# Graph attention: leaky scores formed by ScalarE and TensorE, neighbour lists ordered by one-hot products

## What was changed

In the first attention VectorE's leaky step goes. ScalarE makes `bend(t)`, a Relu of 0.8 times the score sum, into `tmp` or `hcT`. TensorE makes `straight(t)`, a row product for 0.2 times the row part, plus the mask, transposed by an identity in the same accumulation, in psA or psD. VectorE's `masked` then takes one difference of the two. The transposed mask in SBUF, TensorE's transposes and ScalarE's copies for it go. All eight passes of select tile 6, which stood before the second attention, move into the loop of the first one, beside those of tile 5. For the lists, VectorE marks positions as one-hots, TensorE multiplies them with the keys (`sort_lists`), and VectorE turns the result into `order`; GpSimd's scatter and the reload go.

```diff
@@ ScalarE @@
-            def move_maskT(g):
-                for t in range(T):
-                    act.wait_ge(maskT_ps, 8 * g + t + 1)
-                    nc.scalar.copy(maskT[:, :, t * P:(t + 1) * P], psDb[:, t % 2]).then_inc(maskT_sb, 1)
+            def bend(g, t):
+                if t >= 2:
+                    act.wait_ge(score_ready, 16 * g + t - 1)
+                nc.scalar.activation((tmp, hcT)[t % 2][:, :], psC[:, :], ACT.Relu, bias=colneg[:, t:t + 1]).then_inc(bend_sb, 1)
...
                 projections(g, 0)
+                act.wait_ge(scores_sb, 2 * g + 1)
+                act.sem_inc(act_turn, 1)
+                bend(g, 0)
+                bend(g, 1)
                 for t in range(T):
                     softmax(g, 0, t)
+                    if t + 2 < T:
+                        bend(g, t + 2)
                     if t >= 1:
                         scale_rows(g, t - 1)
                 scale_rows(g, T - 1)
@@ VectorE @@
+            def mark(placed_at):
+                dve.wait_ge(dve_step, placed_at)
+                for t in range(T):
+                    last = V.tensor_scalar(onehot[:, t, :], countdown[:, :], position[:, t:t + 1], None, ALU.is_equal)
+                last.then_inc(onehot_ready, 1)
+            def list_nodes(g, q):
+                dve.wait_ge(lists_ps, g + 1)
+                V.tensor_scalar(order[q][:, :, :], sorted_keys, -1.0, float(N), ALU.mult, ALU.add).then_inc(lists_ready, 1)
...
+                if layer == 0:
+                    dve.wait_ge(bend_sb, 8 * g + t + 1)
+                    dve.sem_inc(dve_turn, 1)
+                    dve.wait_ge(line_ps, 8 * g + t + 1)
+                    dve.sem_inc(dve_turn, 1)
+                    V.tensor_tensor_reduce(out=score[:, t % 2, :], in0=(tmp, hcT)[t % 2][:, :], in1=(psA, psD)[t % 2][:, :],
+                                           scale=-1.0, scalar=3e38, op0=ALU.add, op1=ALU.min,
+                                           accum_out=negmax[:, t:t + 1]).then_inc(score_ready, 1)
...
+            def attention1(g, q, ahead):
+                if ahead:
+                    select_pass(g + 2, q, 5, 0)
+                    select_pass(g + 2, q, 6, 0)
+                for t in range(T):
+                    masked(g, 0, t)
+                    if ahead:
+                        select_pass(g + 2, q, 5, t + 1)
+                        select_pass(g + 2, q, 6, t + 1)
+                    if t >= 1:
+                        invert_sum(g, t - 1)
...
-                if left >= 2:
-                    select(g + 2, q, (6,))
@@ TensorE @@
+            def straight(g, t):
+                line = (psA, psD)[t % 2]
+                if t == 0:
+                    pe.wait_ge(mask_ready, 3 * g + 1)
+                    pe.sem_inc(pe_turn, 1)
+                    pe.wait_ge(proj_sb, 2 * g + 1)
+                elif t == 1:
+                    pe.wait_ge(scores_sb, 2 * g + 1)
+                else:
+                    pe.wait_ge(score_ready, 16 * g + t - 1)
+                for h in range(2):
+                    nc.tensor.matmul(line[:, COLS[h]], score_w[:, 4, :], hT[:, COLS[h]], start=True, stop=False, skip_group_check=True)
+                for i in range(T):
+                    last = nc.tensor.matmul(line[:, i * P:(i + 1) * P], mask[:, i, t * P:(t + 1) * P], ident_bf[:, :],
+                                            start=False, stop=True, skip_group_check=True)
+                last.then_inc(line_ps, 1)
...
+            def sort_lists(g, q):
+                pe.wait_ge(onehot_ready, g + 1)
+                for s in range(T):
+                    for t in range(T):
+                        last = nc.tensor.matmul(sorted_keys[:, s, :], onehot[:, t, s * P:(s + 1) * P], top[q][:, t, 0:KINDS],
+                                                start=(t == 0), stop=(t == T - 1))
+                last.then_inc(lists_ps, 1)
...
                 project(g, 0)
+                straight(g, 0)
+                straight(g, 1)
                 for t in range(T):
                     pe.wait_ge(prob_sb, 16 * g + t + 1)
                     pe.wait_ge(gz_ready, 8 * g + t + 1)
                     for h in range(N // HALF):
                         cols = slice(h * HALF, (h + 1) * HALF)
                         last = nc.tensor.matmul(psB[:, cols], gz[:, t % 2, :], prob[:, t % 2, cols], start=(t == 0), stop=(t == T - 1))
                     last.then_inc(pv_done, 1)
+                    if t + 2 < T:
+                        straight(g, t + 2)
```

More of the change, by code:

```diff
@@ L56, in gnn_stack @@
         h0_rows = [nc.dram_tensor(f"h0_rows{q}", [N + 1, C], F32, kind="Internal").ap() for q in range(2)]
-        lists = nc.dram_tensor("lists", [N, KINDS], U32, kind="Internal").ap()
         agg_rows = nc.dram_tensor("agg_rows", [N, C], F32, kind="Internal").ap()
@@ L75, in gnn_stack @@
         att_cols = sb("att_cols", [P, 4], F32)
-        score_w = sb("score_w", [P, 4, P], F32)
+        score_w = sb("score_w", [P, 5, P], F32)
         conv_w = sb("conv_w", [P, 4, C], F32)
@@ L89, in gnn_stack @@
         key = sb("key", [P, 2, N], F16)
-        top = sb("top", [P, T, 8 * ROUNDS], F16)
-        idx = [sb(f"idx{q}", [P, T, KINDS], U32) for q in range(2)]
+        top = [sb(f"top{q}", [P, T, 8 * ROUNDS], F16) for q in range(2)]
+        node_key = sb("node_key", [P, T], F16)
         order = [sb(f"order{q}", [P, T, KINDS], U32) for q in range(2)]
@@ L96, in gnn_stack @@
         placed = sb("placed", [P, T], F32)
-        position = [sb(f"position{q}", [P, T], U32) for q in range(2)]
+        position = sb("position", [P, T], F32)
         gath = sb("gath", [P, GROWS * C], F32)
@@ L103, in gnn_stack @@
         mask = sb("mask", [P, T, N], BF16)
-        maskT = sb("maskT", [P, T, N], BF16)
+        onehot = sb("onehot", [P, T, N], F16)
         hn = sb("hn", [P, T, C], F32)
@@ L138, in gnn_stack @@
         psA, psB, psC, psD = [ctx.enter_context(nc.psum_tensor(n, [P, N], F32)) for n in ("psA", "psB", "psC", "psD")]
+        sorted_keys = psC[:, HALF:HALF + T * KINDS].rearrange("p (t c) -> p t c", t=T)
         counts = psC[:, 0:T * KINDS].rearrange("p (t c) -> p t c", t=T)
-        psDb = psD[:, :].bitcast(BF16).rearrange("p (h t i) -> p h t i", h=2, t=T)
         consts_ready = sem("consts_ready")
@@ L152, in gnn_stack @@
         dve_turn = sem("dve_turn")
+        act_turn = sem("act_turn")
         pe_turn = sem("pe_turn")
@@ L166, in gnn_stack @@
         rank_ps = sem("rank_ps")
-        position_ready = sem("position_ready")
-        listed = sem("listed")
-        lists_in = sem("lists_in")
+        onehot_ready = sem("onehot_ready")
+        lists_ps = sem("lists_ps")
+        lists_ready = sem("lists_ready")
         gathered = [sem(f"gathered{t}") for t in range(T)]
@@ L182, in gnn_stack @@
         mask_ready = sem("mask_ready")
-        maskT_ps = sem("maskT_ps")
-        maskT_sb = sem("maskT_sb")
+        bend_sb = sem("bend_sb")
+        line_ps = sem("line_ps")
         hn_ready = sem("hn_ready")
@@ L256, in load_kinds @@
                 sp.dma_start(kraw[:, t % 3, :], adj_v[g, t]).then_inc(kraw_in[t % 3], 16)
[L258 to L261, removed]
             def load_agg(g, first=False):
@@ L306, in _ @@
             load_adj(1, 1)
-            load_lists(0, 0)
             store_h0(1, 1)
@@ L313, in _ @@
             load_x(1, 1)
-            load_lists(1, 1)
             load_agg(0, first=True)
@@ L338, in iteration @@
                     store_h0(g + 2, q)
-                    load_lists(g + 2, q)
                 if left >= 3:
@@ L376, in _ @@
             nc.gpsimd.memset(atleast[:, :, KINDS:KINDS + 1], 0.0)
-            for q in range(2):
-                nc.gpsimd.iota(idx[q][:, :, SAMPLES], pattern=[[P, T]], base=0, channel_multiplier=1)
+            nc.gpsimd.iota(node_key[:, :], pattern=[[-P, T]], base=N, channel_multiplier=-1, allow_small_or_imprecise_dtypes=True)
             nc.gpsimd.affine_select(out=before_bf[:, :], in_=ones_bf[:, :], compare_op=ALU.is_gt, fill=0.0, base=0,
@@ L391, in gather_slot @@
                     in_offset=bass.IndirectOffsetOnAxis(ap=order[q][:, t, s:s + 1], axis=0))
-            def scatter_lists(g, q):
-                pool.wait_ge(position_ready, g + 1)
-                pool.sem_inc(pool_turn, 1)
-                for t in range(T):
[L398 to L401, removed]
             def scatter_best(g, q, t):
@@ L450, in gather_tile, with gather @@
                 pool.sem_inc(rest_done, 1)
-            def gather(g, q, first=False, last=False):
+            def gather(g, q, first=False):
                 pool.wait_ge(h0_stored, 16 * g + 16)
                 pool.sem_inc(pool_turn, 1)
-                pool.wait_ge(lists_in, 16 * g + 16)
+                pool.wait_ge(lists_ready, g + 1)
                 for t in range(T):
@@ L460, in gather @@
                         scatter_best(g, q, t - 3)
-                if not last:
-                    scatter_lists(g + 1, 1 - q)
                 for t in range(4, T):
```

(140 more changed lines are left out.)

## The program it belongs to

```
h = relu(layernorm(x));  x = x + sample_max(adj, h)   # max over the first 25 neighbours, then a linear layer
h = relu(layernorm(x));  x = x + att1(h, adj)         # first attention
h = relu(layernorm(x));  x = x + att2(h, adj)         # second attention
h = relu(layernorm(x));  x = x + conv(h, adj)         # two graph convolutions

# att1
h = x @ W;  s1 = h @ a1;  s2 = h @ a2
e = leaky_relu(s1[:, :, None] + s2[:, None, :], negative_slope=0.2)
att = softmax(where(adj > 0, e, -9e15), axis=1)
out = elu(att @ h)
```

## Where the time went without the edit

| what | before |
|---|---|
| time, median of 3 runs | 1871.19 us (1870.13 to 1874.44) |
| profiled execution | 1869.31 us, span 1867.3 us, granted clock 0.82 in the mean |
| VectorE busy | 1493.8 us (80%) |
| GpSimd busy | 1171.8 us (63%) |
| TensorE busy | 969.9 us (52%) |
| ScalarE busy | 677.3 us (36%) |
| one select pass (MAX8, L712) | 256 times, 1222 ns each |
| list scatter (L398) | 64 times, 1035 ns each, on GpSimd |
| a mask of all eight tiles (L845) | 2346 ns for 128x8192 bf16 on VectorE |

### Its profile

How to read it: one execution, slowest core, us unless ns; L and a number is a source line. 1 busy time by engine, 2 the same in 40 slices (tenths; PEclk the granted TensorE clock), 3 DMA queues, 4 the chain that set the end, 5 groups by cost and what they waited for, 6 DMA issues and landing times.

```text
span 1867.3 us, 17791 instructions
## 1 busy us (share of the span) xinstructions
PE 969.9 (52%) x5350; PEld 638.7 (34%) x5350; DVE 1493.8 (80%) x2502; ACT 677.3 (36%) x1118; POOL 1171.8 (63%) x1120
## 2 busy tenths in 40 slices
PE   0000006237654775447644676377554774578477
PEld 0000004026231633235322634164323642454263
DVE  8999834988898987998899988998889836853663
ACT  2000003225343443335433444354433554444343
POOL 0067777777777857776677767785777767760000
PEclk9999997768877877868778787777766888788989
DMA  5223324221552235222532145223521152221000
GB/s 177 82 88 84 85 73 123 61 72 45 154 149 53 63 112 174 63 70 66 161 112 61 49 149 143 58 63 111 172 63 48 46 164 51 51 79 46 0 1 12
DMA packets 105886, 160.38 MB, mean 86 GB/s; under 512 B 29670, under 2 KB 72684, under 8 KB 105708
## 3 DMA queue, kind: packets, MB, share of 16 engines
q1 hardware_dynamic: 70380, 89.47, 14.9%
q0 software_dynamic: 35328, 69.08, 14.9%
HBM read 145.04 MB, written 13.44 MB: 85 GB/s over the span
## 4 chain that ended last, share of the span: by engine, by line
DVE 33%; PE 20%; POOL 20%; issue 19%; ACT 6%; DMA 2%; POOLq 0%; DVEq 0%; ACTq 0%; SPq 0%
POOL gath L389 18%; DVE top L712 8%; DVE key L714 6%; PE psB L1107 5%; PE psA L1024 4%; DVE score L769 3%; DVE best L740 3%; PE psA L1073 2%; DVE stats L675 2%; DVE key L701 2%; ACT maskT L512 1%; PE psB L993 1%; PE psA L1088 1%; PE psC L1137 1%; ACT prob L496 1%
## 5 line engine op out<-in xcount | busy, mean ns | idle before, releaser
L389 POOL DMA_INDIRECT gath<-h_rows,order x976 | 1034.3, 1060 | 353.3 <-issue 348.1
L712 DVE MAX8 top<-key 128x8 f16<-128x1024 f16 x256 | 309.1, 1222 | 7.5 <-DVE key L701 0.9
L740 DVE TENSOR_REDUCE best<-gath 128x128 f32<-128x3200 f32 (+3 forms) x64 | 221.7, 3477 | 80.7 <-DMA gath<-h_rows,order 79.7
L496 ACT ACTIVATE prob<-score,negmax 128x1024 f32<-128x1024 f32 x128 | 147.0, 1149 | 294.1 <-DVE negmax L769 168.1
L1107 PE MATMUL psB<-prob,gz 128*128 128x512 f32 x256 | 144.2, 697 | 187.3 <-ACT gz L506 187.3
L714 DVE MATCH_REPLACE8 key<-top,key 128x1024 f16<-128x1024 f16 x192 | 231.6, 1209 | 0.0
L993 PE MATMUL psB<-ident,hn 128*128 128x128 f32 x192 | 52.1, 428 | 233.6 <-ACT hn L535 216.4
L1024 PE MATMUL psA<-mask,score 128*128 128x512 bf16 x768 | 169.3, 380 | 1.0 <-ACT score L567 0.8
L398 POOL DMA_INDIRECT lists<-idx,position x64 | 66.2, 1035 | 127.7 <-DVE position L731 110.0
L1107 PEld LDWEIGHTS psB<-prob,gz 128*128 128x128 f32 x256 | 50.1, 215 | 276.2 <-ACT prob L496 223.9
L535 ACT ACTIVATE hn<-xs,shift,root 128x128 f32<-128x128 f32 x168 | 66.9, 480 | 204.3 <-DVE shift L688 204.3
(11 more groups left out here) (135 smaller groups left out, 1837.1 us busy)
## 6 DMA issues: line engine op xcount, KB each, us to landing
raw<-in_adj_dram SPq DMA_DIRECT2D x64, 512.0 KB, 3.8
kraw<-in_adj_dram SPq DMA_DIRECT2D x64, 512.0 KB, 5.8
gath<-h_rows,order POOLq DMA_INDIRECT x976, 2.6
h<-in_x_dram SPq DMA_DIRECT2D x8, 512.0 KB, 10.5
h_rows<-h SPq DMA_DIRECT2D x8, 512.0 KB, 7.6
xs<-in_x_dram SPq DMA_DIRECT2D x8, 512.0 KB, 4.2
hn<-agg_rows SPq DMA_DIRECT2D x8, 512.0 KB, 6.5
out_dram<-xs SPq DMA_DIRECT2D x8, 512.0 KB
```

Source lines behind the costliest of these rows:

```text
L389: return nc.gpsimd.indirect_dma_start(out=dst, out_offset=None, in_=h0_rows[q][:, :], in_offset=bass.IndirectOffsetOnAxis(ap=order[q][:, t ...
L496: nc.scalar.activation(prob[:, t % 2, :], score[:, t % 2, :], ACT.Exp, bias=negmax[:, t:t + 1], scale=-1.0, accum_out=total[:, t:t + 1]).t ...
L712: last_pass[t] = step(V.max(top[:, t, eight], keys))
L740: V.tensor_reduce(out=best[:, t, :], in_=rows.rearrange("p (s c) -> p c s", c=C), axis=AX_X, op=ALU.max).then_inc(reduced, 1)
```

## A guess before measuring

VectorE was taken to bound the first attention, and a new ring to leave it idle; -10 - 4 + 3 + 4 + 30 us per graph, near +26 at a mixed clock, eight times less the opening, gave 2065 us, range 2000 to 2150.

## Timing with the edit

Run time went up by 12.6%.

The changed kernel took 2107.43 us (2104.29 to 2109.84) against 1870.66 us for the kernel before in the same comparison: a ratio of 1.126, 95% interval 1.124 to 1.128, or 237 us more. The profiled execution took 2109.84 us, with a span of 2108.1 us and a mean granted clock of 0.811.

The account below looks back on a forecast made before the run.

Parts of the forecast that it names:

- The ring: First attention: line t waits behind product t-2, gz and the reciprocal; about 5 us idle VectorE per tile, some 30 per graph.
- +26 us per graph: Whole graph: net loss forecast with a mixed clock, taken eight times, less the shorter opening, for about +195 us.
- the forecast's other terms: Per graph beside the ring: leaky step -10, linear-layer wait -4, one-hots and list conversion +3, second attention's wait +4 us.
- +23 at the full clock: Whole graph: sum of savings and costs, -10 - 4 + 3 + 4 + 30 us, at the full clock.
- +45 at the lower: Whole graph: about +45 us at the lower clock, where the product takes 3.58 us and VectorE's wait nears 9.
- The reciprocal behind two passes: First attention: VectorE issues the reciprocal that gz t-2 needs only behind score t-1 and two select passes.
- Moved passes and their wait: Second attention: moving tile 6 only changes which stage its passes fill; the wait for scores there is some 4 us.
- The leaky steps: First attention, VectorE: a step of 1.29 us goes eight times per graph, saving about 10 us.
- the 4.23 us wait for the linear layer: Head of a graph: with the mask transposes gone, most of this wait goes, counted as -4 us per graph.
- The opening: Start of the kernel: without scatter and reload it may shorten by some 10 us, once.
- The one-hots: Lists: one-hots and list conversion add about 3 us per graph, priced by the table's mask operation.
- The other side: First attention: two select passes per tile cover the lines, only savings remain, about 1775 us; faster by over 0.2%: 0.07.

## Afterwards

### Why the prediction was right

Forecast were 2065 us, 195 us more than before; measured were 237 us more, at 2107.43 us.

**The main cause.** TensorE issued the line of tile t+2 (its row product and mask products) behind the product of tile t, and thereby closed a ring in which nothing overlaps VectorE's next score: score, passes, reciprocal, row scaling, product, line, score. The interval from score to score rose from 3.64 to about 10.1 us, and VectorE waited 371.5 us for lines. With the line issued ahead of the product, and nothing else changed, the interval fell to 4.66 us and the kernel took 1851.98 us, 0.991 of the time before. The order of two groups of instructions on one engine costs 255 us; the work they do does not.

**The ring was forecast, its parts too.** The prediction named the chain reciprocal, row scaling 0.39, product 1.95, line 1.95, mask products 0.62, and put VectorE's wait at 5 us per tile at the full clock and 9 at the lower. The trace showed 6.52 to 7.70 us for six tiles of each graph that has select passes in the loop, and 8.6 to 8.9 us in the last two graphs, whose loops hold no select passes.

**The term that was too small.** The sum took +26 us per graph, at a mixed clock, of which the ring was 33; a steady graph grew from 202.3 to 235.6 us, by 33, and its six waits came to 41. With 41 for the ring the forecast's other terms give +34. What was too small is the weight of the lower clock: +26 lies only a seventh of the way from the forecast's +23 at the full clock to its +45 at the lower. In the steady graph the product took 2.75 to 3.78 us and the line 2.5 to 3.0, where the forecast's row at the full clock had 1.95. TensorE stood idle for about 4.2 us of each turn, and the granted clock of the loop was 0.79. With the order turned round TensorE's gap was 0.52 us, the granted clock 1.00, the product 1.98 us and the line 1.88. The ring thus cost twice, by its waits and by the lower of TensorE's two clocks, 1.2 and 2.4 GHz. In the turn with product 2.93 and line 2.68 the clock made up about 1.75 of the 10.08 us, and without it VectorE's wait of 6.52 us would have been 4.8, close to the forecast 5 (an estimate from these rows). The Trainium skill, TensorE: Matmul & The Clock Gate, Part 1, says of this gate that "the default state is throttled, and activity releases the throttle"; the windows of these two loops, 0.79 and 1.00, agree with it.

**The reciprocal behind two passes.** The prediction had the ring wait for the reciprocal that stands behind two select passes. That is only half of it. With the passes of tile 6 put back ahead of the second attention the reciprocal came 1.1 us earlier but the row scaling only 0.18 us, because ScalarE has the exponential (1.15 us) and the bend (ScalarE's Relu, 1.09 us) in front of it. The kernel then took 2097.99 us, with intervals of 9.9 us. Moving the passes back does not open the ring.

**Moved passes and their wait.** A 4 us wait ahead of the second attention was forecast, where the passes of tile 6 had stood; it was 5.92 us in a steady graph.

**The small terms.** The leaky steps gave back their 82.5 us of VectorE, and the 4.23 us wait for the linear layer at the head of a steady graph went, as forecast. The opening became 10 us shorter, as forecast too. The one-hots cost 479 ns a tile, not the 0.29 us that a mask operation of eight tiles in 2.3 us suggested, 26.1 us in all; the stage that holds them still came out within 0.2 us in a steady graph, which suggests that they mostly filled waits. Not seen in the forecast: the attention loops now run one pass too many for tiles 5, 6 and 7, since the list conversion that closed the passes is gone and the loop still counts to eight. MATCH_REPLACE8 ran 210 times against 192 before; at 1.21 us and its 0.08 us load these are 23 us of VectorE. No run took only them out, so what they cost in time is open.

**The other side.** The strongest case for a gain was that two passes per tile would cover the lines, so that only the savings remain, at 1775 us; a faster kernel was given a chance of 0.07. Even with the line ahead of the product the time stays at 1852 us. A turn is then 4.66 us, in which the exponential waits for the product of the tile before last, and VectorE still waits 98.9 us in front of its scores. Its waits for gathered rows are 79.6 us there, about the 80.7 before. With the lists by one-hots alone, and the first attention as before, the kernel took 1857.21 us, 0.995 of the time before, so the lists are a small gain and no part of the loss, and taking the leaky step from VectorE was worth at most some 5 us more even in the better order, a difference that the intervals of the two runs do not part.

### What to carry to other kernels

When work moves from the busiest engine to one that is idle, draw the order in which that engine will issue it: an engine takes its instructions in program order, and a producer put behind a consumer of the same loop makes a ring, whatever the busy shares say. Put the work that runs ahead (here the line for t+2, which needs only score t) in front of the work that waits (here the product for t, which needs a reciprocal behind score t+1). Such a ring can be seen in a profile when the engine that was busiest begins to wait for the one that took over its work (VectorE for TensorE, 371.5 us where it was 0.5), while that one waits in turn for the others and neither is full.

### What was not expected of the hardware

VectorE's comparison of 128x1024 float16 values with one float32 value per partition took 479 ns, against 2.3 us for a comparison and multiplication of 128x8192 bfloat16 values with constants, which is 0.29 us per 1024. Most of the difference need not come from the kind of operand: in the same trace a TENSOR_SCALAR of 128x8 float32 values still took about 0.2 us, so that a short instruction cannot be priced as a share of a long one. An estimate with 0.2 us plus an eighth of what is left of the 2.3 us gives 0.46 us.

The score step cost the same, 1.22 us against 1.215, with its second operand from PSUM in float32 and the first from SBUF as with the first from PSUM and the second from SBUF in bfloat16.
